# Ternary weights by one rounding instruction and ScalarE's sign, and the second batch's token statistics beside the first up projection

### Which function is being tuned?

```
x: (8, 512, 512)    Wq, Wk, Wv, Wo: (512, 512)    w_fc: (2048, 512)    w_proj: (512, 2048)

def ternarize_weights(w):
    gamma = mean(abs(w))
    return sign(round(w / (gamma + 1e-6))) * gamma
def bitlinear(x, w):                 # forward value
    xn = layer_norm(x)               # eps 1e-6
    return einsum('bsd,od->bso', absmax_quant(xn), ternarize_weights(w))
def ffn(x):
    return bitlinear(gelu(bitlinear(x, w_fc)), w_proj)
def attn(x):                         # 16 heads of 32, rope on q and k, causal softmax
    return softmax(mask(rope(x @ Wq.T) @ rope(x @ Wk.T).T / sqrt(32))) @ (x @ Wv.T) @ Wo.T

xn = layernorm(x)
out = x + attn(xn) * silu(ffn(xn))
```

### What does the change do?

A unit is now made by one VectorE instruction over 1,024 columns: the raw weight times 1/(gamma + 1e-6), plus 1.5 * 2^23 (`LIFT`), in f32, which rounds to the nearest whole number. TensorE transposes these f32 values, eight blocks into two banks instead of one, and ScalarE writes the sign of what is left after taking `LIFT` off. All eighths of w_fc's magnitudes are summed by VectorE, six of them before the last two units of w_k; w_proj's stay on ScalarE, in other places. Units are made, turned and kept at other points of the rotation and of the up projection. The last pair's high parts are copied by ScalarE after the first gelu, and w_proj's mean is joined after the first up step. The second batch's token statistics stand after up steps 9 to 12.

```diff
+FIRST_STATS_AFTER = (9, 10, 11, 12)
...
-        rings = [split_buf[:].rearrange("p a (b s) t -> p (a b) s t", s=2), ctxT[:].rearrange("p a (b s) t -> p (a b) s t", s=2),
+        rings = [split_buf[:].rearrange("p a (b s) t -> p (a b) s t", s=2),
                  arena_f[:, 0:2048].bitcast(F16).rearrange("p (b s t) -> p b s t", b=4, s=2)]
-        below = gate[:].rearrange("p a t -> p (a t)").bitcast(F16).rearrange("p (a t) -> p a t", a=8)
+        rounded = [gate[:].rearrange("p (s a) t -> p s (a t)", s=2),
+                   ctxT[:].rearrange("p a b t -> p (a b t)").bitcast(F32).rearrange("p (s c) -> p s c", s=2)]
...
-        TURNS_AFTER_QK = [[8, 9], [10, 11], [], [], fu[0:1], fu[1:2], fu[2:3], fu[3:4]]
-        TURNS_IN_UP = {1: fu[4:12], 4: fu[12:13], 6: fu[13:14], 8: fu[14:15], 10: fu[15:16]}
-        MADE_AFTER_ROPE = [fu[0:1], fu[1:4], [], fu[4:12]]
-        MADE_AFTER_UP = {1: fu[12:13], 3: fu[13:14], 5: fu[14:15], 7: fu[15:16]}
-        FC_SUMS_AFTER_V = [(0, 1), (2,), (3,), ()]
-        PROJ_SUMS_BEFORE_ROPE = [(0, 1), (2, 3), (4, 5, 6, 7), ()]
-        KEPT_BEFORE_ROPE = [[], [], fu[0:4], []]
-        KEPT_IN_UP = {0: fu[4:12], 4: fu[12:13], 6: fu[13:14], 8: fu[14:15], 10: fu[15:16]}
+        TURNS_AFTER_QK = [[8, 9], [10, 11], [], [], fu[0:2], fu[2:3], fu[3:4], fu[4:5]]
+        TURNS_IN_UP = {0: fu[5:7], 1: fu[7:8], 2: fu[8:10], 3: fu[10:11], 4: fu[11:12], 6: fu[12:13], 7: fu[13:14], 8: fu[14:15], 9: fu[15:16]}
+        MADE_AFTER_ROPE = [fu[0:2], fu[2:5], fu[5:8], fu[8:12]]
+        MADE_AFTER_UP = {3: fu[12:13], 4: fu[13:14], 5: fu[14:15], 6: fu[15:16]}
+        PROJ_SUMS_BEFORE_ROPE = [(), (0, 1, 2), (3, 4), ()]
+        KEPT_BEFORE_ROPE = [[], fu[0:2], fu[2:5], []]
+        KEPT_IN_UP = {0: fu[5:7], 1: fu[7:8], 2: fu[8:10], 3: fu[10:11], 4: fu[11:12], 6: fu[12:13], 7: fu[13:14], 8: fu[14:15], 9: fu[15:16]}
+
         OUT_TURNS_AFTER_QK = [[], ou[0:1], ou[1:2], ou[2:3], ou[3:4], [], [], []]
...
+            if n_first <= u < n_first + n_tern:
+                return 6 if u % 2 == n_first % 2 else 0 if u < n_first + 4 else 3
...
-                        pe.wait_ge(w_kept, u - 2 if u < 5 else u - 1)
-                    for k in range(8):
+                        pe.wait_ge(w_kept, u - 2 if u < 5 else u if u == n_first else u - 1)
+                    if u == n_first + 5:
+                        pe.wait_ge(rope_prod_ready, 16)
+                    for k in range(8 if n_first <= u < n_first + n_tern else 0):
+                        mm = pe.transpose(banks[:, turn_bank(u) + k // 4, (k % 4) * P:(k % 4 + 1) * P],
+                                          rounded_unit(u)[:, k * P:(k + 1) * P], ident32[:])
+                    for k in range(8 if u < n_first or u >= n_first + n_tern else 0):
...
-                        if first and (pair, half) == (0, 1):
+                        if first and (pair, half) == (1, 0):
...
-                if first:
-                    add_magnitudes(1)
...
-                        pe.wait_ge(w_kept, n_first + f // 2 + 1)
-                    if first and f == 1:
-                        pe.wait_ge(ffn_scl_step, 5)
...
+                    if first and f == 0:
+                        add_magnitudes(1)
...
+                if unit[0] != "attn":
+                    lifted = banks[:, turn_bank(u):turn_bank(u) + 2, :].rearrange("p b c -> p (b c)")
                 if unit[0] == "fc":
                     dst = fcT[:, :, unit[1] * P:(unit[1] + 2) * P].rearrange("p c (o n) -> p o c n", o=2)
-                    mm = nc.scalar.copy(dst, src.rearrange("p (o c n) -> p o c n", o=2, c=ND))
+                    mm = nc.scalar.activation(dst, lifted.rearrange("p (o c n) -> p o c n", o=2, c=ND), ACT.Sign, bias=col(MINUS_LIFT))
                 elif unit[0] == "proj":
                     _, o, f = unit
-                    mm = nc.scalar.copy(projT[:, 4 * f:4 * f + 8, o * P:(o + 1) * P], src.rearrange("p (f n) -> p f n", f=8))
+                    mm = nc.scalar.activation(projT[:, 4 * f:4 * f + 8, o * P:(o + 1) * P], lifted.rearrange("p (f n) -> p f n", f=8),
+                                              ACT.Sign, bias=col(MINUS_LIFT))
                 else:
...
+                for pair in range(3 if first else 4):
+                    for k in PROJ_SUMS_BEFORE_ROPE[pair] if first else []:
+                        sum_magnitudes(k)
+                    for n, u in enumerate(KEPT_BEFORE_ROPE[pair] if first else []):
+                        keep_weights(u)
+                        if pair == 2 and n == 1:
+                            for k in range(5, N_ABS):
+                                sum_magnitudes(k)
+                    for u in OUT_KEPT_BEFORE_ROPE[pair] if b == 1 else []:
+                        keep_weights(u)
+                    split_rotated(pair)
...
+                    if first and f == 0:
+                        split_rotated(3)
...
+                step(2, nc.vector.tensor_scalar(col(DIV + m), gamma, BIT_EPS, None, ALU.add))
...
-                nc.vector.tensor_scalar(col(MTHR + m), col(THR + m), -1.0, None, ALU.mult).then_inc(thresholds, 1)
-                dve.wait_ge(thresholds, m + 1)
-
-            def ternary(u):
-
-                k, m, parts = u - n_first, int(units[u][0] == "proj"), raw_parts(units[u])
-                for p in range(2):
-                    nc.vector.tensor_scalar(below[:, (2 * k + p) % 8, :], parts[p], col(MTHR + m), None, ALU.is_lt).then_inc(w_below, 1)
-                dve.wait_ge(w_turned, u - 3 if k >= 4 else n_first)
-                for p in range(2):
-                    dve.wait_ge(w_below, 2 * k + p + 1)
-                    made = nc.vector.scalar_tensor_tensor(ring(u)[:, p, :], parts[p], col(THR + m), below[:, (2 * k + p) % 8, :],
-                                                          ALU.is_gt, ALU.subtract)
-                made.then_inc(w_unit_ready, 1)
+                nc.vector.reciprocal(col(INV_DIV + m), col(DIV + m)).then_inc(divisors, 1)
+                dve.wait_ge(divisors, m + 1)
+
+            def round_weights(u):
+
+                k, m = u - n_first, int(units[u][0] == "proj")
+                if k >= 4:
+                    dve.wait_ge(w_turned, u - 3)
+                nc.vector.tensor_scalar(rounded_unit(u), raw_part(units[u]), col(INV_DIV + m), LIFT,
+                                        ALU.mult, ALU.add).then_inc(w_unit_ready, 1)
 
             def scale_of(k, m, bank, floor):
...
+            def absolute_sum(k):
+
+                width = F * D // P // N_ABS
+                nc.vector.tensor_reduce(w_part[:, k:k + 1], raw_fc.rearrange("p c d -> p (c d)")[:, k * width:(k + 1) * width],
+                                        AX_X, ALU.add, apply_absolute_value=True).then_inc(w_abs_dve, 1)
...
-                for u in range(ND, 3 * ND):
+                for u in range(ND, 3 * ND - 2):
+                    split_weights(u)
+                dve.wait_ge(w_dma[4], 16)
+                for k in range(N_ABS - 2):
+                    absolute_sum(k)
+                for u in range(3 * ND - 2, 3 * ND):
...
+                for k in range(N_ABS - 2, N_ABS):
+                    absolute_sum(k)
...
+                    stats_after = FIRST_STATS_AFTER if first else STATS_AFTER
+                    if f in stats_after and not last:
+                        token_statistics(b + 1, stats_after.index(f))
+                    if f == FC - EARLY - 1 and not last:
                         join_statistics(b + 1)
                     if f >= FC - EARLY:
...
-                if first:
-                    statistics(1)
```

More of the change, by code:

```diff
@@ L30 @@
 MASKED = -1e30
+LIFT = 1.5 * 2 ** 23
 KEY_COLS = [0, 512, 1024, 896]
@@ L53 @@
 N_ABS = 8
-ABS_ACT = 4
 DOWN_MATMULS = 2 * FC
@@ L160, in program @@
         w_hi_ready, w_unit_ready = sem("w_hi_ready"), sem("w_unit_ready")
-        w_below = sem("w_below")
         w_turned, w_kept = sem("w_turned"), sem("w_kept")
-        thresholds = sem("thresholds")
+        divisors = sem("divisors")
         rowsum_ps, rowsum_kept = sem("rowsum_ps"), sem("rowsum_kept")
@@ L196, in program @@
         S_Q, S_K, S_V, S_O, INV, EXP_SCALE, SVO = 0, 1, 2, 3, 4, 8, 9
-        G_FC, G_PROJ, INV_G, THR, MTHR, BIT_EPS_G, HALF_GP = 10, 11, 12, 13, 15, 17, 18
+        G_FC, G_PROJ, INV_G, DIV, INV_DIV, BIT_EPS_G, HALF_GP, MINUS_LIFT = 10, 11, 12, 13, 15, 17, 18, 19
         def col(c):
@@ L229, in turn_bank, with rounded_unit, raw_part @@
                 return (6, 7, 0)[u]
+            if n_first <= u < n_first + n_tern:
+                return 6 if u % 2 == n_first % 2 else 0 if u < n_first + 4 else 3
             return 6 + (u + 1) % 2
         def ring(u):
-            return rings[(u >= n_first) + (u >= n_first + n_tern)][:, u % 4]
-        def raw_parts(unit):
+            return rings[u >= n_first][:, u % 4]
+        def rounded_unit(u):
+            return rounded[u // 2 % 2][:, u % 2, :]
+        def raw_part(unit):
             if unit[0] == "fc":
```

(50 more changed lines are left out.)

### What does the profiler show before the change?

The page is one execution under the profiler, slowest core; times in us unless marked ns, Lnnn a source line. Parts: engine busy times, 40 slices in busy tenths (PEclk is TensorE's granted clock), DMA queues, the critical chain, the costliest instruction groups (busy, mean ns, idle before and its releaser), DMA issues.

```text
span 1241.8 us, 20030 instructions
## 1 busy us (share of the span) xinstructions
PE 1164.2 (94%) x7580; PEld 560.7 (45%) x7580; DVE 877.1 (71%) x1488; ACT 789.9 (64%) x1494; POOL 522.8 (42%) x894
## 2 busy tenths in 40 slices
PE   4857998999999999999989999999989999999997
PEld 3423453444544454444534445444544445444553
DVE  7799884779755786469735797558844698557864
ACT  3655777348681697538863487726955389825975
POOL 2022425246352645247342463426343473525524
PEclk9987999999999999999989999999999999999999
DMA  8345001380015501091001900165000920136010
GB/s 287 145 52 86 2 3 27 61 144 18 3 26 60 119 10 28 1 137 51 3 26 18 153 18 3 27 71 117 1 28 1 106 82 1 28 38 99 18 37 35
DMA packets 52537, 67.30 MB, mean 54 GB/s; under 512 B 9304, under 2 KB 34264, under 8 KB 51928
## 3 DMA queue, kind: packets, MB, share of 16 engines
q1 hardware_dynamic: 52440, 66.01, 27.8%
HBM read 31.98 MB, written 8.40 MB: 33 GB/s over the span
## 4 chain that ended last, share of the span: by engine, by line
PE 56%; DVE 23%; ACT 15%; DMA 4%; issue 2%; SPq 0%; POOL 0%; DVEq 0%; ACTq 0%
PE banks L367 23%; PE banks L515 9%; ACT banks L762 8%; PE banks L486 8%; PE banks L600 5%; PE banks L569 5%; DVE arena L1027 4%; DVE mix L1003 4%; DVE arena L1025 4%; ACT arena L783 4%; PE banks L463 2%; DVE ctxT L856 2%; DMA stacks<-in_L_ffn_w_fc_dram 2%; DMA stacks<-mix 2%; DVE mix L906 1%
## 5 line engine op out<-in xcount | busy, mean ns | idle before, releaser
L515 PE MATMUL banks<-projT,arena 128*128 128x512 f16 x1024 | 294.8, 381 | 0.0
L762 ACT ACTIVATE banks<-banks,mix,scl 128x512 f32<-128x512 f32 (+2 forms) x384 | 250.1, 698 | 4.9 <-POOL mix L1197 2.2
L1003 DVE TENSOR_REDUCE mix<-banks 128x1 f32<-128x384 f32 (+3 forms) x352 | 221.1, 639 | 29.8 <-PE banks L470 16.7
L486 PE MATMUL banks<-xT,fcT 128*128 128x512 f16 x1024 | 231.8, 385 | 6.1 <-ACT xh_buf L733 6.1
L783 ACT ACTIVATE arena<-banks,scl 128x1280 f32<-128x1280 f32 x128 | 164.8, 1328 | 79.6 <-PE banks L569 76.7
L1190 POOL TENSOR_TENSOR xh_buf<-xh_buf 128x512 f32<-128x512 f32 x120 | 153.0, 1275 | 108.3 <-ACT xh_buf L733 104.3
L1181 POOL TENSOR_TENSOR split_buf<-xr_buf,split_buf 128x512 f16<-128x512 f32 x64 | 74.2, 1181 | 247.8 <-ACT split_buf L722 247.8
L367 PE MATMUL banks<-xT,qkT 128*128 128x512 f16 x768 | 169.6, 381 | 0.0
L486 PEld LDWEIGHTS banks<-xT,fcT 128*128 128x128 f16 x1024 | 98.5, 99 | 131.0 <-ACT xh_buf L733 15.2
L1197 POOL TENSOR_SCALAR mix<-mix,scl 128x1 f32<-128x1 f32 (+1 forms) x288 | 76.2, 265 | 184.0 <-DVE mix L1003 183.5
L722 ACT CAST split_buf<-xr_buf 128x512 f16<-128x512 f32 x64 | 37.7, 617 | 164.6 <-DMA stacks<-split_buf 85.0
(11 more groups left out here) (147 smaller groups left out, 1588.8 us busy)
## 6 DMA issues: line engine op xcount, KB each, us to landing
stacks<-split_buf SPq DMA_DIRECT2D x192, 128.0 KB, 5.4
xr_buf<-in_L_attn_x_dram SPq DMA_DIRECT2D x8, 1024.0 KB, 7.2
out_dram<-arena SPq DMA_DIRECT2D x32, 256.0 KB, 2.3
resid<-in_L_attn_x_dram SPq DMA_DIRECT2D x28, 256.0 KB, 6.6
stacks<-in_L_ffn_w_fc_dram SPq DMA_DIRECT2D x1, 4096.0 KB, 27.2
arena<-in_L_ffn_w_proj_dram SPq DMA_DIRECT2D x1, 4096.0 KB, 14.4
mix<-norm_row SPq DMA_DIRECT2D x8, 256.0 KB, 4.7
v_sb<-in_L_attn_Wv_dram SPq DMA_DIRECT2D x1, 1024.0 KB, 8.2
```

The costliest lines, as they stand in the source:

```text
L486: mm = pe.matmul(banks[:, UP_BANKS[f % NUB], :], fcT[:, c, f * P:(f + 1) * P], xT[:, part, c, :], start=(c == 0 and part == 0), stop=(c == ...
L515: mm = pe.matmul(banks[:, 6 + t % 2, :], lhs, projT[:, f, :], **ends)
L762: mm = nc.scalar.activation(block, block, ACT.Exp, scale=col(EXP_SCALE), bias=exp_bias[:, i, h0 + k:h0 + k + 1], accum_out=row_sum[:, i, h ...
L1003: nc.vector.tensor_reduce(row_max[:, i, h0:h0 + n], scores_of(r), AX_X, ALU.max).then_inc(max_ready, 1)
```

### How long did it take before?

| | |
|---|---|
| profiled execution, its own time | 1243.58 us |
| its span | 1241.8 us, mean granted clock 0.983 |
| TensorE busy | 1164.2 us (94%) |
| VectorE, ScalarE, GpSimd busy | 877.1, 789.9, 522.8 us |
| share of the chain that ended last | TensorE 56%, VectorE 23%, ScalarE 15%, DMA 4% |
| TensorE's waits from 30 to 215 us for a ternary unit (L341 for L856) | 15.8 us, 11 times, longest 4.4 |
| TensorE's wait for L1088 there (L578) | 4.3 us, once |
| eight f16 transposes of a unit (L341) | 0.61 us at the full clock |
| an up step of eight matmuls (L486) at the full clock | 1.73 us |
| ScalarE's copy of a unit (L653, L656) | 1.01 us |
| VectorE's four sums of magnitudes (L898) | 4.6 us in all |
| a table load of ScalarE | 1.28 us |
| the first batch's rope sums end, its up projection ends | 77.8 us, about 139 us |

### What was expected?

VectorE was taken as the limit up to the end of the first batch's up projection; 18 us there and in the rotation plus 4 us from the statistics made 22 to 23 us, so 1223 us, range 1212 to 1235.

### Did it help?

The edit saved 2.7% of the run time.

The kernel takes 1207.47 us after the change (median of 4 runs, 1204.92 to 1211.12) and 1241.12 us before it (4 runs). The ratio is 0.9733, with a 95% interval from 0.9668 to 0.9798: 2.7% faster, some 33 us. The forecast was 1223 us with a range of 1212 to 1235; the direction was right, and the gain was about half again as large as the 22 to 23 us of the sum.

A forecast was written before the change was run, and what follows sets the result against it.

The forecast's parts named there:

- the sum: Whole kernel: 18 us from up projection and rotation, 4 us from the statistics, later batches unchanged; 22 to 23 us gained.
- The main cause: First batch to the end of its up projection: VectorE is the limit, mostly making ternary weights, 48.1 us for 16 units.
- The instruction: Making of units on VectorE: one 1,024-column instruction takes 1.1 us, so 17.6 us instead of 48.1, 30 us less.
- The failed step: First batch's up projection: TensorE needs 39 us, with engines' waits on each other 45 us instead of 61.
- The rotation: Stage before the first batch's up projection: 2 us shorter, part of the 18 us gained.
- The statistics: Second batch's token statistics, with normalising on GpSimd behind them: TensorE's wait of 4.3 us goes, 4 us come back.
- The f32 turns: TensorE's transposes of ternary units: eight take 1.0 us against 0.61, some 6 us more over 16 units.
- The sign: ScalarE's copies of turned units become a sign at about the same 1.0 us.
- the way by which the kernel might have become slower: ScalarE's sign outside the gelu's table: nine switches, 23 us, kernel ends at 1251 us; slower by over 1% chance 0.05.

### Why the prediction had the direction right and the gain a third too small

**The main cause.** VectorE's time in making the ternary weights was the path of the first batch up to the end of its up projection. The forecast said so, and it is shown: one rounding instruction a unit takes 15.4 us for 16 units where two pairs of compares took 48.1, and the up projection ended 28.6 us earlier (110.2 us instead of 138.8). With the rounding done three times over, which brings VectorE back to 44.9 us and leaves all else as changed, the up projection ended at 139.1 us, and the kernel took 1235.0 us beside 1239.2 before the change and 1207.5 after it. With it done twice, 13.2 us more of VectorE, the up projection ended 13.2 us later; counted from the first rope product it is 12.1 us.

**The instruction.** The forecast took 1.1 us for one over 1,024 columns, from 0.57 us for 512. Undisturbed it takes 0.745 us, and 0.96 on average. The 0.57 was itself a mean with disturbed ones; the undisturbed compare over 512 columns takes 0.47 us. From these two, though they are not the same operation, an estimate is 0.53 ns for each further column and 0.20 us for the start. The Trainium skill says in "VectorE: DVE Perf Modes", section "Mode 2×_2P — use both read ports for one tensor", that a one-tensor instruction from SBUF yields two results per cycle even in f32; with the same page's clock of 0.96 GHz that is an estimated 0.52 ns a column, and the trace agrees. This saving was put 2.2 us too low (30.5 against 32.7).

**The failed step: how long the up projection is once VectorE is lighter.** The forecast summed TensorE to 39 us, added 6 us for engines waiting on each other, and so had 45 us instead of 61, a gain of 16. From the last rope sum to the end of the up projection it measured 36.4 us instead of 61.1, a gain of 24.7, so this term was 8.7 us too small. TensorE was busy 35.5 us of the 36.4 and idle 0.8. So the 6 us of waits did not come (5.2 us of the miss), and its own work was 3.5 us shorter than the forecast had it. The forecast counted 16 up steps and 11 turns of 1.0 us; one up step (1.73 us) and two turns had been done ahead of the last rope sum, and the other nine turns took 0.87 us each. Three score rounds of 0.28 us, which the forecast left out, go the other way. VectorE was busy 31.5 us and ScalarE 29.3, where the forecast had about 36 for each. With the units made, turned and kept at their old points the up projection ended 3.8 us later in the trace, and the kernel took 1207.8 us beside 1207.5; most of the waits stay away by the shorter instruction alone.

**The rotation (the q and k projections with rope, ahead of the up projection).** Two us were forecast there, and the last rope sum came 3.9 us earlier. The rotation itself was 1.5 us shorter (26.3 us from the first rope product instead of 27.8). The other 2.4 us stand there before the first unit is made: the first rope product started at 47.5 us instead of 49.95, not later, although four further absolute sums, 4.6 us, stand ahead of it on VectorE. They took the place of VectorE's idle time there, 6.4 us of waiting for TensorE's turns before and 0.5 after; and TensorE's two waits for copies of ScalarE there, 2.7 and 1.6 us before, are gone from the trace; ScalarE has four sums less to make ahead of them. Not all of the 2.4 us is the change's: in eight traces this point lay at 48.3 to 49.95 us with the old sums and at 47.5 to 48.6 with the new ones, 1.2 us apart in the mean.

**The statistics.** The forecast gave them 4 us, TensorE's single wait of 4.3 us. In the trace the stretch from the row maxima to the second batch is 5.3 us shorter, and with the statistics moved alone the second batch begins 5.9 us earlier, 5.4 of it behind the up projection; the kernel took 1233.3 us beside 1241.7 then. The mechanism was as said: after 2.8 us of VectorE came ten small GpSimd instructions, 4.5 us from the first to the end of the last, and the power for the gate's scale stood behind them in the queue. The term was 1.3 us too small, and what it left out is TensorE's clock: behind the wait of 4.3 us it was busy 32.8 us at a granted clock of 0.95 with what took 31.4 us at 1.00 after the change.

**What was right on the sides.** The f32 turns cost TensorE more, as forecast: 1.04 us from the first to the end of the last of eight, where the f16 ones took 0.61, and this doesn't undo the gain. The sign cost ScalarE 1.1 us a unit and no table load: three loads in the first 215 us before and after. That was the way by which the kernel might have become slower, and the trace rules it out. Its time of 1251 us does not add up in the forecast: 23 us of loads on the forecast 1223 us give 1246, and the slower turns were in the 1223 already. The Trainium skill says in "ScalarE: Activation LUTs", section "Table sets: the hidden batching unit", that cheap functions such as copy and abs stand in every set; no load stands between a gelu and a sign here either.

**The rival by the clock.** TensorE's granted clock from 78 to 99 us went from 0.69 to 1.00, and one could credit the gain to that. With extra matmuls in the waits of the kernel before, the clock there was 0.85 and from 99 to 139 us 1.00, and the kernel took 1240.8 us beside 1239.2. From the first rope product to the end of the up projection that trace has 88.6 us beside 88.9. With the rounding done three times the clock fell again, to 0.75. So in the up projection the clock followed TensorE's waiting. From 78 to 99 us it was not raised to 1.00 by itself in any run.

**What stays open.** The parts make 33.9 us by the start of the second batch, and the ratio says 33 us. The 1.7 us after that are not explained: from that point on the same code took between 1017.7 and 1026.5 us in the eight profiled executions, which is more than 1.7 us of spread.

### What carries over to other kernels?

When one engine is full and the others wait for it, price the stage after the change by summing the next engine's own work, with the durations of its back-to-back rows, and do not add the waits of the old schedule: here 17.0 us of them became 0.6 with the engine that was relieved. Leave out of the sum what the next engine can do ahead of the stage. Then look which part of the relieved work lies ahead of the first point where the next engine needs it; there nearly each microsecond counted here, and idle time that a window shows behind that point did not hide it. To size a cause in the trace, repeat the suspected instruction in place and see how far the milestone moves, counted from a point ahead of the first repeated instruction, as the milestone also carries whatever shifted earlier.

### What was not expected of the hardware?

- One f32 instruction of VectorE over 1,024 columns took 0.745 us, and 1.3 to 1.66 us when GpSimd was already running beside it. VectorE's and then GpSimd's timeline of the kernel after:

```profile
58.59 2.32 DVE L870 TENSOR_SCALAR ctxT<-stacks,scl 128x1024 f32<-128x1024 f32 x2
60.83 1.64 DVE L870 TENSOR_SCALAR gate<-stacks,scl 128x1024 f32<-128x1024 f32 x1
```

```profile
58.80 3.12 POOL L1202 TENSOR_TENSOR split_buf<-xr_buf,split_buf 128x512 f16<-128x512 f32 x2 [5.06 <-ACT split_buf L724]
```

  Three instructions beside GpSimd's two took 3.96 us instead of 2.24. Where VectorE's started first (at 85.82 us, 0.74 us long) GpSimd's was the longer one, 1.67 us from 86.02 instead of 1.27. The Trainium skill says in "SBUF — State Buffer", section "SBUF: two separate sides", that the two engines share a pair of ports, which the one that starts first holds for a whole instruction; the trace agrees with that.
- Doing each unit's rounding twice moved the end of the up projection by the full 13.2 us although VectorE was busy only 17.4 of 21 us from 78 to 99 us in the kernel after.
- Filling TensorE's waits with matmuls raised its granted clock in the same windows, from 0.69 to 0.85 and from 0.91 to 1.00, and the kernel's time did not move (1240.8 us beside 1239.2).
- Repeating work on VectorE slowed TensorE too: after a wait of 4.7 us eight f32 turns took 1.9 us instead of 1.04 (granted clock 0.79 from 78 to 99 us, 1.00 in the kernel after), and VectorE then waited 2.6 us for TensorE instead of 0.5.
